# Query stage with the rotation summed in PSUM, the key rotations spread over its heads, and idle identity turns at the start

**Trace summary.** One profiled execution on the slowest core, in us unless ns is written; L12 is line 12 of the kernel. 1 busy time (PEld: TensorE's weight loads), 2 busy tenths in 40 slices (PEclk: granted clock), 3 DMA queues, 4 the chain that ended last, 5 costly groups with the idle time before them and its releaser, 6 DMA issues. The chain is left out here.

```text
span 490.0 us, 7906 instructions; the slowest of 8 cores (487.1 to 490.0 us)
## 1 busy us (share of the span) xinstructions
PE 418.0 (85%) x2709; PEld 313.6 (64%) x2709; DVE 328.1 (67%) x637; ACT 219.8 (45%) x596; POOL 200.6 (41%) x186
## 2 busy tenths in 40 slices
PE   0794888973797899899799999999999997778996
PEld 0562334531364566666587898999999886556885
DVE  4206999998199868676236877777777778653342
ACT  1142344432364447465145455655644554425432
POOL 2159656589399500200015546444554443211000
PEclk9996999998659599999999999999999999999999
DMA  7930226000155000000040005003000300000001
GB/s 181 177 72 0 75 57 190 1 1 0 49 174 195 1 1 1 0 3 1 0 194 1 1 2 194 2 1 143 15 1 1 115 1 1 2 0 1 1 1 43
DMA packets 14074, 23.27 MB, mean 47 GB/s; under 512 B 5673, under 2 KB 12526, under 8 KB 13268
## 3 DMA queue, kind: packets, MB, share of 16 engines
q1 hardware_dynamic: 12516, 21.46, 15.0%
q0 software_dynamic: 832, 1.06, 1.1%
q10 hardware_dynamic: 688, 0.26, 0.2%
HBM read 22.24 MB, written 0.52 MB: 46 GB/s over the span
## 5 line engine op out<-in xcount | busy, mean ns | idle before, releaser
L357 DVE TENSOR_TENSOR q_straight<-q_straight,q_crossed 96x512 f32<-96x512 f32 x32 | 57.3, 1828 | 15.5 <-POOL q_crossed L243 14.9
L243 POOL TENSOR_TENSOR q_crossed<-q_crossed,sin_q 96x1024 f32<-96x1024 f32 x16 | 39.8, 2488 | 22.3 <-ACT q_crossed L197 22.3
L815 POOL TENSOR_TENSOR group_low<-staging,group_high 128x512 fp32r<-128x512 f32 (+1 forms) x18 | 33.2, 1859 | 37.4 <-ACT group_high L1083 37.4
L283 PE MATMUL q_big_ps<-q_q_full,staging 128*96 128x512 f32 x64 | 32.7, 635 | 7.8 <-DVE q_straight L363 6.7
L500 PE MATMUL a_weight_ps<-ident,a_weights 128*86 128x128 f32 x192 | 30.9, 304 | 5.8 <-DVE a_weights_t L621 5.8
L556 ACT ACTIVATE a_weights<-a_score_ps,a_peak 128x257 f32<-128x257 f32 x64 | 29.6, 469 | 10.0 <-DVE a_peak L616 9.8
L197 ACT ACTIVATE q_crossed<-q_big_ps 96x1024 f32<-96x1024 f32 x16 | 16.3, 1020 | 39.2 <-DVE q_straight L357 35.3
L633 DVE TENSOR_SCALAR a_weights<-a_weights,a_inverse 128x257 f32<-128x257 f32 x64 | 32.3, 547 | 1.1
L309 PE MATMUL q_query_ps<-q_straight,q_gmap 96*64 96x512 f32 x64 | 17.4, 667 | 15.9 <-DVE q_straight L357 15.9
L69 PE MATMUL s_vg_ps<-group_low,rows_high 128*128 128x512 f32 x64 | 28.0, 438 | 1.9 <-ACT s_values L1049 1.8
L500 PEld LDWEIGHTS a_weight_ps<-ident,a_weights 128*86 128x86 f32 x192 | 21.6, 134 | 12.3 <-issue 10.5
(11 more groups left out here) (255 smaller groups left out, 1224.8 us busy)
## 6 DMA issues: line engine op xcount, KB each, us to landing
staging<-in_slot_w SPq DMA_DIRECT2D x4, 2304.0 KB, 10.9
staging<-in_wq SPq DMA_DIRECT2D x4, 512.0 KB, 12.7
fold_w<-in_xwo_t SPq DMA_DIRECT2D x1, 2048.0 KB, 13.1
staging<-in_ffn_a SPq DMA_DIRECT2D x1, 1856.0 KB, 8.2
staging<-in_wkq SPq DMA_DIRECT2D x4, 384.0 KB, 7.4
staging<-in_ffn_b SPq DMA_DIRECT2D x1, 1344.0 KB, 6.8
staging<-in_ctx POOLq DMA_DIRECT2D x2, 510.0 KB, 12.0
fold_w<-in_wqr_t SPq DMA_DIRECT2D x1, 768.0 KB, 12.1
```

Source lines behind the costliest of these rows:

```text
L243: pool.tensor_tensor(crossed[h % 2][:, :, :, :], crossed[h % 2][:, :, :, :], over_batches(rotation["sin_q"][:, :, :]), ALU.mult).then_inc( ...
L283: last = pe.matmul(big_ps[h % 2][0:QC, c, :], wkq_raw[k % 2][:, j, c * QC:(c + 1) * QC], q_full[h % 2][:, :], start=True, stop=True)
L357: last = dve.tensor_tensor(straight[h % 4][:, c, :, :], straight[h % 4][:, c, :, :], crossed[h % 2][:, 1 - c, :, :], ALU.add)
L815: pool.tensor_tensor(low, part_of(staging[m % 2], part), high.bitcast(F32), ALU.subtract).then_inc(low_ready[part], 1)
```

**Old kernel.**

| | before |
|---|---|
| median of three runs | 493.62 us |
| profiled execution | 491.85 us, slowest core's span 490.0 us |
| spans of the eight cores | 487.1 to 490.0 us |
| busy share PE / DVE / ACT / POOL | 85% / 67% / 45% / 41% |
| GpSimd's sine product (L243) | 16 of 2488 ns, 22.3 us idle before them |
| DMA packets, those under 2 KB | 14074, 12526 |

**Computes.**

```
q_hk  = (layernorm(x) @ Wq.T) per head            # 16 heads, K = 128
q_big = einsum('bshk,hkq->bshq', q_hk, w_kc_q)    # 192 wide
q_big = q_big * cos_q + rotate_half(q_big) * sin_q
kv_r  = kv_c * cos_k + rotate_half(kv_c) * sin_k  # 257 keys, 64 wide
q_r   = einsum('bshq,hqr->bhsr', q_big, W_qr)
k_r   = einsum('bld,hdr->bhlr', kv_r, W_kr)
attn  = softmax(q_r . k_r)
ctx_c = einsum('bhsl,bld->bhsd', attn, kv_r)
x     = x + (ctx_c through w_kc_kv, heads joined) @ Wo.T
```

**Patch.**

- Of the 16 heads the odd ones ("own") have both products made by VectorE, straight from PSUM; the even ones ("shared") keep ScalarE's copy and GpSimd's sine product. The cosine product is written back to the big PSUM tile, and the sums read it there.
- GpSimd rotates the keys of all 16 batches in the query stage, one step of two batches in every second head; the attention rotates none. A rotated key is stored once instead of twice, and the attention's turn of the keys becomes two products into the two halves of its PSUM tile.
- The fold uses two halves of the partitions, one head of a pair in each.
- Weights and keys lie in the input as the chip wants them, and the order of the loads is another; the keys are loaded from SyncE's queue.
- TensorE transposes the identity 28 times ahead of the first row tile and 12 times behind the last.

```diff
+        own = range(1, H, 2)
+        keys_at = {t: t // 2 for t in range(0, H, 2)}
-        quarters_at = {H - 3: (0, 1), H - 1: (2, 3)}
+        quarters_at = {H - 3: (0, 1), H - 2: (2, 3)}
...
+            load_wq(0)
+            load_wkq(0)
+            load_wq(1)
+            sp.dma_start(fold_w[:, 0:NP * (CQ + CD)], w["fold"]).then_inc(s["g_loaded"], 16)
+            for k in range(2):
+                half = slice(k * B // 2, (k + 1) * B // 2)
+                sp.dma_start(raw[:, half, :, :].rearrange("p b c d -> p b (c d)"), w["ctx"][:, half, :]).then_inc(raw_loaded[k], 16)
...
-            early = [n for n in range(B // 2 // KB) if n not in keys_at.values()]
-            for n in early:
-                rotate_keys(pool, s, raw, turning, rotation, keys, n * KB, n)
...
+            def turn_nothing(times):
+
+                for n in range(times):
+                    pe.transpose(big_ps[0][:, 0, n % 4 * P:(n % 4 + 1) * P], ident[:, :], ident[:, :])
+            turn_nothing(28)
...
+            turn_nothing(12)
...
-                    until(pe, s["big_ready"], h - 1)
-                    until(pe, s["straight_ready"], h - 1)
+                    until(pe, s["turned_ready"], h - 1)
...
-                    for c in range(2):
-                        last = dve.tensor_tensor(straight[h % 4][:, c, :, :], straight[h % 4][:, c, :, :], crossed[h % 2][:, 1 - c, :, :], ALU.add)
...
+                    big = big_ps[h % 2][0:QC, :, :].rearrange("p c (b s) -> p c b s", s=S)
+                    if h in own:
+                        dve.wait_ge(s["big_done"], h + 1)
+                        dve.tensor_tensor(crossed[h % 2][:, :, :, :], big, over_batches(rotation["sin_q"][:, :, :]), ALU.mult).then_inc(s["own_crossed"], 1)
+                    else:
+                        dve.wait_ge(s["big_ready"], shared(h))
+                    dve.tensor_tensor(big, big, over_batches(rotation["cos_q"][:, :, :]), ALU.mult).then_inc(s["straight_ready"], 1)
...
+                    for c in range(2):
+                        last = dve.tensor_tensor(straight[h % 4][:, c, :, :], big[:, c, :, :], crossed[h % 2][:, 1 - c, :, :], ALU.add)
+                    last.then_inc(s["turned_ready"], 1)
...
-    for e in range(2):
-        last = pool.tensor_tensor(keys[:, mine, :, e, :], direct, swap, ALU.add)
-    last.then_inc(s["keys_ready"], 1)
+    pool.tensor_tensor(keys[:, mine, :, :], direct, swap, ALU.add).then_inc(s["keys_ready"], 1)
...
-            for n in range(B // 2 // KB):
-                rotate_keys(pool, s, raw, turning, rotation, keys, B // 2 + n * KB, n)
...
-                        last = pe.transpose(turn_ps[:, c * LN:(c + 1) * LN], keys[:, b, c, :, :].rearrange("p e d -> p (e d)"), ident[0:LN, 0:LN])
+                        for e in range(2):
+                            last = pe.matmul(turn_ps[e * CD:(e + 1) * CD, c * LN:(c + 1) * LN], keys[:, b, c, :], ident[0:LN, 0:LN], start=True, stop=True)
```

More of the change, by code:

```diff
@@ L36 @@
 HG = H // PIECES
-LC, LN = 3, 86
+LC, LN, LP = 3, 86, 96
 KB = 2
@@ L91, in make_queries @@
         wq = halves("wq", [P, 2, DC, HG * HK])
-        wqr, wkr = (fold_w[0:R, lo:hi].rearrange("p (h c) -> p h c", h=H) for lo, hi in ((0, H * CQ), (H * CQ, H * (CQ + CD))))
-        gmap = sb("gmap", [QC, H, 2, CD])
+        wqr, wkr = (fold_w[:, lo:hi].rearrange("p (a c) -> p a c", a=NP) for lo, hi in ((0, NP * CQ), (NP * CQ, NP * (CQ + CD))))
+        gmap = sb("gmap", [QC, NP, 2, 2, CD])
         xt = halves("xt", [P, DC, ROWS])
@@ L105, in make_queries @@
         wq_raw, wkq_raw = ([carve(P, shape) for _ in range(2)] for shape in ([DC, HG * HK], [HG, CQ]))
-        rows = carve(P, [2, D])
+        rows = carve(P, [NT, D])
         q_full = [sb(f"q_full{n}", [P, ROWS]) for n in range(2)]
@@ L115, in make_queries @@
         x_loaded = [sem(f"q_x_loaded{i}") for i in range(NT)]
-        ident_loaded, rotation_loaded, cleared = sem("q_ident_loaded"), sem("q_rotation_loaded"), sem("q_cleared")
+        ident_loaded, rotation_loaded = sem("q_ident_loaded"), sem("q_rotation_loaded")
         wq_loaded, wkq_loaded = ([sem(f"q_{n}_loaded{k}") for k in range(PIECES)] for n in ("wq", "wkq"))
@@ L125, in make_queries, with shared @@
         block = ctx.enter_context(nc.Block())
-        HH = H // 2
         FOLD_AT = (-1, 0)
-        keys_at = {H - 5: 2, H - 3: 3}
+        FA = NP // len(FOLD_AT)
+        own = range(1, H, 2)
+        keys_at = {t: t // 2 for t in range(0, H, 2)}
+        def shared(h):
+            return sum(k not in own for k in range(h + 1))
         HQ, PQ = H // 4, NP // 4
         quarter_ps = [q_ps[0][:, :], q_ps[1][:, :], big_ps[0][:, 0, :], big_ps[0][:, 1, :]]
-        quarters_at = {H - 3: (0, 1), H - 1: (2, 3)}
+        quarters_at = {H - 3: (0, 1), H - 2: (2, 3)}
         def split_at(t):
-            return t + 7 if HG <= t + 7 < H else None
+            return t + 5 if HG <= t + 5 < H else None
         def head_weights(h, half):
@@ L156, in _, with load_wq, load_wkq @@
                 sp.dma_start(x_sb[:, i, :], tiles[i]).then_inc(x_loaded[i], 16)
-            for k in range(PIECES):
+            def load_wq(k):
                 until(sp, s["wq_low_ready"], HG * (k - 1))
                 sp.dma_start(wq_raw[k % 2], w["wq"][k]).then_inc(wq_loaded[k], 16)
+            def load_wkq(k):
                 until(sp, s["big_done"], HG * (k - 1))
[L161 to L167, removed]
+                sp.dma_start(wkq_raw[k % 2], w["wkq"][k]).then_inc(wkq_loaded[k], 16)
+            load_wq(0)
[5 more added lines that the diff above has]
+                sp.dma_start(raw[:, half, :, :].rearrange("p b c d -> p b (c d)"), w["ctx"][:, half, :]).then_inc(raw_loaded[k], 16)
+            load_wkq(1)
+            sp.dma_start(wkv[:, :, :].rearrange("p h d -> p (h d)"), w["wkv"]).then_inc(s["o_loaded"], 16)
+            load_wq(2)
+            sp.wait_ge(s["folded"], 2)
+            sp.dma_start(fold_w[:, :], w["xwo_t"]).then_inc(s["o_loaded"], 16)
+            load_wkq(2)
+            load_wq(3)
+            load_wkq(3)
             sp.wait_ge(s["o_loaded"], 32)
@@ L173, in _ @@
             act.dma_start(e_sb["b1"][:, :], w["b1"]).then_inc(s["b1_loaded"], 16)
+            act.wait_ge(x_loaded[NT - 1], 16)
             for n, to in rotation.items():
@@ L192, in step @@
                     act.activation(q_full[h % 2][:, :], q_ps[h % 2][:, :], ACT.Copy).then_inc(s["q_ready"], 1)
-                if at(2) is not None:
+                if split_at(t):
+                    h = split_at(t)
+                    act.wait_ge(wq_loaded[h // HG], 16)
+                    until(act, s["q_done"], h - 2 * HG + 1)
+                    act.activation(head_weights(h, 0), raw_weights(h), ACT.Copy).then_inc(s["wq_high_ready"], 1)
+                if at(2) is not None and at(2) not in own:
                     h = at(2)
@@ L202, in step @@
                 if t in FOLD_AT:
[L203 to L212, removed]
+                    f = FOLD_AT.index(t)
+                    act.wait_ge(s["folded"], f + 1)
+                    for e in range(2):
+                        act.activation(gmap[:, f * FA:(f + 1) * FA, e, :, :].rearrange("p a c d -> p a (c d)"),
+                                       query_ps[e][0:QC, :].rearrange("p (a x) -> p a x", a=FA), ACT.Copy).then_inc(s["fold_copied"], 1)
                 for n in quarters_at.get(t, ()):
@@ L223, in _ @@
             pool.tensor_tensor(rstd[:, :], moments[:, :, 1], minus_half[:, :], ALU.pow).then_inc(s["rstd_done"], 1)
[L224 to L233, removed]
             pool.wait_ge(rotation_loaded, 16 * len(rotation))
-            early = [n for n in range(B // 2 // KB) if n not in keys_at.values()]
-            for n in early:
-                rotate_keys(pool, s, raw, turning, rotation, keys, n * KB, n)
             def step(t, at):
-                if at(2) is not None:
-                    h = at(2)
-                    pool.wait_ge(s["big_ready"], h + 1)
+                if at(1) is not None and at(1) not in own:
+                    h = at(1)
+                    pool.wait_ge(s["big_ready"], shared(h))
                     pool.tensor_tensor(crossed[h % 2][:, :, :, :], crossed[h % 2][:, :, :, :], over_batches(rotation["sin_q"][:, :, :]),
@@ L249, in step @@
                 if t in keys_at:
+                    pool.wait_ge(raw_loaded[keys_at[t] * KB * 2 // B], 16)
                     rotate_keys(pool, s, raw, turning, rotation, keys, keys_at[t] * KB, keys_at[t])
             over_heads(step)
-            pool.wait_ge(raw_loaded[1], 32)
         @block.tensor
@@ L259, in _ @@
                 for c in range(DC):
-                    last = pe.transpose(tile_ps[i][:, c * P:(c + 1) * P], rows[:, i % 2, c * P:(c + 1) * P], ident[:, :])
+                    last = pe.transpose(tile_ps[i][:, c * P:(c + 1) * P], rows[:, i, c * P:(c + 1) * P], ident[:, :])
                 last.then_inc(s["rows_turned"], 1)
+            turn_nothing(12)
             pe.wait_ge(s["xt_low_ready"], NT)
```

(84 more changed lines are left out.)

7 lines of the change are left out of this document (2 added, 5 removed).

**Estimate beforehand.** TensorE was to bound the query stage instead of VectorE: 26 + 15 x 4.4 + 8 us, about 100 us, 31 us earlier. With 4 us off the attention, 493.6 - 31 - 4 gave 459 us, range 449 to 472 us.

**Effect.** Change in run time: -4.5%.

| | before | after |
|---|---|---|
| median, paired runs | 495.35 us | 471.87 us (471.09 to 473.42) |
| ratio, 95% interval | | 0.9551 (0.948 to 0.9621) |
| profiled execution | 491.85 us, span 490.0 us | 473.42 us, span 471.4 us |
| spans of the eight cores | 487.1 to 490.0 us | 462.1 to 471.4 us |
| busy share PE / DVE / ACT / POOL | 85 / 67 / 45 / 41% | 89 / 63 / 45 / 35% |

The kernel became faster, by 21.8 us from 493.62 to 471.87 us; the forecast was about 35 us. The spans of the cores now lie 9 us apart instead of 3, and the time is that of the slowest.

The account below looks back on a forecast made before the run.

Parts of the forecast that it names:

- The bound before: Query stage before the attention: VectorE sets the pace before the change, at about 5.2 us a head.
- the price of a sum: VectorE's sums in the query stage: 0.68 us each out of PSUM instead of 1.83 us from SBUF.
- the bound pass to TensorE: Query stage after the change: TensorE bounds at 4.25 us a head, VectorE averages 3.5 us, GpSimd near 4 us.
- the start: Start of the query stage: first sum near 26 us instead of 41.2 us.
- The reason given for the earlier start: GpSimd rotated keys first; spreading that rotation over the heads was to bring the first sum from 41.2 to near 26 us.
- The identity turns: Ahead of the query products: they raise TensorE's clock before 16.4 us, worth 2 to 3 us, included in the 26 us.
- The pace: Query stage, head to head: 4.4 us a head, with a little added for waits between TensorE, VectorE and GpSimd.
- The attention: Attention stage: loses GpSimd's second half of key rotations, has twice as many key-turn products; 4 us less in all.
- The tail: End of the query stage, behind the 15 head steps: 8 us.

**Why the prediction was right in direction and too large.**

**The main cause of the measured gain.** The kernel went from 493.6 to 471.9 us because three parts of the query stage became shorter, told here for the slowest core before and after. The largest part: from the first to the last sum 79.4 us became 70.1 us, because the sums read PSUM and VectorE no longer works almost without a pause (76.5 of 79.4 us before, 50.0 of 70.1 us after). With the sums alone put back to SBUF the kernel took 479.2 us and that stretch 78.3 us, so this part is shown, with 7.3 us of the time. The price of a sum is not all that run shows: a sum cost 1.02 us there, not the 1.83 us of before, beside half as many sine products on GpSimd, and TensorE waited 12.1 us for a PSUM tile that was released only behind the sums; what share that hold has was not tried. The first sum came 7.9 us earlier, at 33.3 instead of 41.2 us, and the attention started 6.0 instead of 10.2 us behind the last sum. These two parts were read from the traces, and which edits brought them was not isolated.

**The bound before and the price of a sum: right.** The forecast put VectorE as the bound before and priced a sum out of PSUM at 0.68 us from a subtraction that already read PSUM. It saw the bound pass to TensorE at 4.25 us a head; that pace came only when a key rotation was moved as well, as told below.

**The step that failed most: the start, with the first sum forecast at 26 us and measured at 33.3 us.** It was reasoned that the query products would begin at 16.4 us as before, or earlier in effect through the identity turns. They began at 22.5 us, and the first sum came 10.8 us behind them. The change lets ScalarE wait for the last rows before it issues the rotation tables; the cosine table's issue then took 7.4 us behind the large loads, and ScalarE's split of the rows stands behind it in the same in-order queue. That wait is in the whole diff, not in the excerpt shown; the forecast passed over it. With the tables issued early the products began at 15.1 us on the slowest core, and on five of the eight cores the first sum came at 23.2 to 27.0 us, about as forecast. Yet the kernel took 468.9 us, 2.9 us less by the medians (ratio to the kernel before 0.9492, 0.9425 to 0.9559, against 0.9551, 0.948 to 0.9621, for the change as it is: the intervals overlap), for the sine table, issued at 3.5 us, landed at 28 us on the slowest core. DMA: Bandwidth & Descriptors in the Trainium skill, section Issuing engines are not separate DMA queues, says that transfers run on the same 16 DMA engines whichever engine started them; the trace fits that, for those engines were busy 0.95 to 1.00 of the time from 6 to 24 us on that core, while ScalarE's small table was under way beside SyncE's loads.

**The reason given for the earlier start was not what counted.** The forecast credited it to GpSimd no longer rotating keys first. With the first two rotations put back ahead of the heads the kernel took 469.8 us and the first sum started at 34.6 us, not near 41 us. The context rows now land near 20 us, and the two rotations fit between 25.5 us, when the tables are there, and ScalarE's first copy, done at 32.1 us. Before, GpSimd could not start on the rows until 29.7 us, behind ScalarE's first copy, which was done at 27.3 us; whether the spreading would have been enough with rows as late as that was not tried.

**The identity turns: worth nothing that the time shows.** They were given 2 to 3 us. Behind them TensorE stood idle for 9.6 us, the granted clock was 0.50 (1.2 of 2.4 GHz) when the query products began, and these were 0.43 us apart, as without any turns. Without the turns the kernel took 473.1 us, with an interval that overlaps. With the tables early, and no idle time behind the turns, the first twelve products took 2.9 us with the turns and 5.2 us without; the kernel took 468.9 and 469.2 us, for on the slowest cores the tables were what the first sum waited for.

**The pace: 4.4 us a head forecast, 4.7 us measured** (70.1 us over 15 steps on the slowest core, 68.1 to 69.1 us on the others). The sum allowed for small waits between engines that each have time to spare, and did not look at the order in GpSimd's queue. The key rotation of 3.2 us stands ahead of the next sine product, which starts 2.1 us late, and VectorE waits up to 3.3 us for it. With the rotation moved behind the sine product the stretch took 64.0 us, 4.3 us a head, TensorE's own time as forecast, and the kernel 466.1 us, 5.8 us less. TensorE's granted clock over the stretch was 1.00 there and 0.94 in the kernel as changed, so the waits and the clock share this gain in a proportion that was not measured.

**The attention: 4 us less forecast, 2.2 us more measured on the slowest core, about 2 us less in the median of the cores.** It took 106.1 to 114.6 us on the eight cores, where it had taken 111.6 to 112.5 us. The core with 106.1 us had a mean granted clock of 0.96 in it, the one with 114.6 us 0.90; before, it was 0.88 to 0.91. Both began near the lower level (0.52 in the first ten microseconds) and parted behind that (1.00 against about 0.78 in the next ten). The time goes by the slowest of eight, whose spans range from 462.1 to 471.4 us. Why the clocks part, and what the doubled key turns cost, was not tried.

The tail was forecast at 8 us and took 6.0 us. The misses up to the attention's start are 7.3 us in the start and 4.1 us in the pace, less 2.0 us in the tail: 109.4 us instead of 100.

**What to carry to other kernels.**

Price a stage not only by each engine's work but by the order in the in-order queues: a short product that another engine waits for belongs ahead of long work that nobody waits for, here worth 5.8 us at no cost. Before crediting an early start, follow each operand back to its load, and look for a load issue or a wait that stands in front of compute in the same queue. Idle products that raise TensorE's clock are worth a try only where work follows them at once and where TensorE's speed is on the path: here 9.6 us of idle time behind them left nothing of their effect, and without idle time the 2.2 us that they gave were hidden by a late load.

**What the runs showed of the hardware that was not expected.**

One and the same SBUF sum of 96 x 512 on VectorE cost 0.68 to 3.57 us before, 0.67 to 2.82 us (mean 1.02) with the sums alone put back to SBUF and GpSimd making half the sine products, and 0.68 to 0.69 us with one operand in PSUM. GPSIMD Engine Reference in the Trainium skill, section Specifications, says that GpSimd's SBUF interfaces are shared with VectorE, with contention where a VectorE instruction has two SBUF inputs; these rows agree, with the spread gone as soon as one input is in PSUM.

Writing the cosine product back to PSUM in place cost 1.22 us, as much as writing it to SBUF (1.21 us).

The slowest core is not always the same one, and a gain that only some cores see is lost in part: with the tables issued early the median of the cores' spans fell from 465.6 to 458.7 us, the slowest from 471.4 to 467.8 us.
